# A graph-attention layer and two graph-convolution layers on 8192 nodes: the input stage worked octet by octet, with part of the edge packing moved behind the first attention turns

## The diff under test

The normalising, turning and scoring of the rows now goes octet by octet (eight blocks), with ACT copying the turned rows to SBUF and adding up their sums in the same instruction. The projection follows after the scores. The features are multiplied straight out of PSUM into a ring of 32 blocks, stored in eight parts instead of four. SN's first part and the first two loads of XR are issued inside the input stage. Only the edges of the first group are needed when the attention begins, and they are now loaded and packed by units of 1024 rows by 1024 columns: three units in the input stage, the first two loaded at once, and five at the ends of the attention's first five turns. HMAX becomes a bound instead of a largest value. The largest-feature reductions and the 64-block products for the mean are gone. The core of the diff:

```diff
+FIRST_UNITS = 3
+UNIT_KEEP_AT = {TURN * (o - FIRST_UNITS + 1) + CHUNK - 1: o for o in range(FIRST_UNITS, PLANES)}
...
     def load_tile(self, pool, T):
+
+        if T == 0:
+            pool.wait_ge(self.units_packed, 2 * PLANES)
         for c in range(STRIPS):
-            self.load_strip(pool, T, c)
-
-    def pack(self, pe, T, o):
+            pool.wait_ge(self.strips_packed, T * STRIPS + (c + 1))
+            pool.sem_inc(self.loads_waited, 1)
+            pool.dma_start(self.CA[:, c, :], self.strips[PLANES + T, c]).then_inc(self.strip_in[c], 16)
+
+    def load_unit(self, pool, o):
+        for t in range(PLANES):
+            if o > 1:
+                pool.wait_ge(self.units_packed, (0 if o == 2 else o - 1) * PLANES + t + 1)
+                pool.sem_inc(self.loads_waited, 1)
+            pool.dma_start(self.unit_place(t, o == 1), self.units[t, o]).then_inc(self.unit_in[o == 1][t], 16)
...
+    def pack_unit(self, pe, kept, turn, second=False):
+
+        words = self.PKP[:].rearrange("p n w -> p (n w)").rearrange("p (b w) -> p b w", b=PLANES)
+        for t in range(PLANES):
+            pe.wait_ge(self.unit_in[second][t], turn * 16)
+            if t == 0:
+                pe.wait_ge(self.pk_ready, kept)
+            pe.sem_inc(self.pack_waited, 1)
+            columns = self.unit_place(t, second).rearrange("p (q b) -> p b q", b=PLANES)
+            for b in range(PLANES):
+                mm = pe.matmul(words[:, b, 8 * t:8 * t + 8], columns[:, b, :], self.PW[:], start=True, stop=True)
+            mm.then_inc(self.units_packed, 1)
...
+    def keep_unit(self, act, o):
+        act.wait_ge(self.units_packed, PLANES * o + PLANES)
+        act.copy(self.PK[:, 0, PLANES * o:PLANES * o + PLANES, :].rearrange("p b w -> p (b w)"),
+                 self.PKP[:].rearrange("p n w -> p (n w)")).then_inc(self.pk_ready, 1)
...
                 sp.dma_start(XQ[:, PLANES * u:PLANES * u + PLANES, :], x_q[u]).then_inc(x_in[u], 16)
+                if u == 0:
...
+            sp.dma_start(SN[:, 0], srow_dram[:, 0:GW].unsqueeze(0).broadcast_to([P, HEADS, GW])).then_inc(s_in[0], 16)
+            for e in range(8):
+
+                sp.wait_ge(lo_done, 2 * e + 2)
+                sp.dma_start(xs_dram[2 * e:2 * e + 2].rearrange("m p x -> p m x"),
+                             X[:, e % 4 * 8:e % 4 * 8 + 8].rearrange("p (m n) i h x -> p m (n i h x)", n=CHUNK)).then_inc(xs_out[e % 4], 16)
+                if e == 3:
+                    sp.wait_ge(xs_out[0], 16)
+                    for m in range(2):
+                        sp.dma_start(XR[:, m * CHUNK:m * CHUNK + CHUNK].rearrange("p n i h x -> p (n i h x)"),
+                                     xs_dram[m]).then_inc(xr_in[m], 16)
+            for q in xs_out:
+                sp.wait_ge(q, 32)
...
+            def score(v):
+                pe.wait_ge(ht_ready, v + 1)
                 for k in range(4):
-                    mm = pe.matmul(PP[:, 2 * s + k // 2, (k % 2) * PC:(k % 2) * PC + PC],
-                                   HT[:, s, k * P:(k + 1) * P], WC[:], start=True, stop=True)
+                    mm = pe.matmul(PS[:, 4 * v + k, :], HT[:, 512 * v + k * P:512 * v + k * P + P], WA[:], start=True, stop=True)
+                mm.then_inc(scored, 1)
+
+            def project(e):
+                if e >= 2:
+                    pe.wait_ge(full, 2 * e - 2)
+                for b in range(PLANES):
+                    mm = pe.matmul(PP[:, e % 2 * 2 + b // 4, b % 4 * P:b % 4 * P + P],
+                                   HT[:, (8 * e + b) * P:(8 * e + b) * P + P], WF[:].rearrange("p h d -> p (h d)"),
+                                   start=True, stop=True)
                 mm.then_inc(projected, 1)
...
+            for v in range(16):
+                turn(v)
+                if v > 0:
+                    score(v - 1)
+                if v == 11:
+                    pe.wait_ge(packing.weights_in, 16)
+                    packing.pack_unit(pe, 1, 1)
+            score(15)
+            project(0)
+            project(1)
...
+            pe.wait_ge(sum_ready, 1)
+            pe.matmul(PT[:, 1, 0:D], SH[:], WF[:].rearrange("p h d -> p (h d)"), start=True, stop=True).then_inc(mean_ps, 1)
+            packing.pack_unit(pe, 2, 1, second=True)
+            for e in range(2, 8):
+                project(e)
+                if e == 5:
+                    packing.pack_unit(pe, 3, 2)
...
+            def rows(v):
+                act.wait_ge(norm_ready, v // 2 * 2 + 2)
+                if v >= 2:
+                    act.wait_ge(turned, v - 1)
...
+            def keep_turned(v):
+
+                act.wait_ge(turned, v + 1)
+                act.activation(HT[:, 512 * v:512 * v + 512], PT[:, v % 2, :], ACT.Copy, accum_out=HSUM[:, v:v + 1]).then_inc(ht_ready, 1)
+
+            deviations_of(0)
+            for u in range(OCT):
+                rows(2 * u)
+                if u > 0:
+                    keep_turned(2 * u - 1)
+                if u + 1 < OCT:
+                    deviations_of(u + 1)
+                rows(2 * u + 1)
+                keep_turned(2 * u)
+                if u == 6:
+                    packing.keep_unit(act, 0)
+            keep_turned(15)
+
+            act.wait_ge(below_max, 1)
+            act.activation(EB[:, 0], DT[:], ACT.Exp).then_inc(exps, 1)
+            act.activation(EB[:, 1], DT[:], ACT.Exp, scale=0.2).then_inc(exps, 1)
+            packing.keep_unit(act, 1)
+            for e in range(8):
+                act.wait_ge(full, 2 * e + 2)
+                if e >= 4:
+                    act.wait_ge(xs_out[e % 4], 16)
+                for c in range(2):
+                    act.copy(X[:, e % 4 * 8:e % 4 * 8 + 8, 0, :, c * HC:(c + 1) * HC],
+                             FULL[:, e % 2, c].rearrange("p (n h) c -> p n h c", h=HEADS)).then_inc(hi_done, 1)
+                if e == 2:
+                    act.wait_ge(row_args, 2)
+                    for c in range(2):
+                        act.activation(AB[:].rearrange("p q (h c) -> p q h c", c=2)[:, :, :, c], Y[:, c], ACT.Exp)
+            packing.keep_unit(act, 2)
...
+            pool.wait_ge(x_in[5], 16)
+            packing.load_unit(pool, 0)
+            packing.load_unit(pool, 1)
+            packing.load_unit(pool, 2)
+            pool.wait_ge(maxima, 1)
+            pool.wait_ge(feature_bound, 1)
...
+            packing.load_tile(pool, 0)
...
+            def features(e):
+
+                if e >= 2:
+                    dve.wait_ge(lo_done, 2 * e - 2)
+                dve.wait_ge(projected, e + 1)
+                rows = PP[:, e % 2 * 2:e % 2 * 2 + 2, :].rearrange("p k (q d) -> p (k q) d", d=HD)
+                factor = EB[:, :, 8 * e:8 * e + 8, :].rearrange("p c n h -> p c (n h)")
+                dve.tensor_tensor(FULL[:, e % 2, :, :, 0:HD], rows.unsqueeze(1).broadcast_to([P, 2, 8 * HEADS, HD]),
+                                  factor.unsqueeze(3).broadcast_to([P, 2, 8 * HEADS, HD]), ALU.mult).then_inc(full, 1)
+                dve.tensor_scalar(FULL[:, e % 2, :, :, HD], factor, HMAX[:], None, ALU.mult).then_inc(full, 1)
+
+            def lo_parts(e):
+                for c in range(2):
+                    dve.wait_ge(hi_done, 2 * e + c + 1)
+                    places = X[:, e % 4 * 8:e % 4 * 8 + 8, :, :, c * HC:(c + 1) * HC]
+                    dve.tensor_tensor(places[:, :, 1], FULL[:, e % 2, c].rearrange("p (n h) c -> p n h c", h=HEADS),
+                                      places[:, :, 0], ALU.subtract).then_inc(lo_done, 1)
...
+            dve.tensor_copy(WA[:], PT[:, 1, 0:2 * HEADS]).then_inc(v_sb, 1)
+            scales_of(0)
+            for u in range(1, OCT):
+                moments_of(u)
+                scales_of(u)
+            dve.wait_ge(ht_ready, 16)
+            dve.tensor_reduce(HS[:], HSUM[:], AX.X, ALU.add).then_inc(sums, 1)
+            dve.wait_ge(sums, 1)
+            dve.tensor_scalar(SH[:], ONES[:], HS[:], 1.0 / N, ALU.mult, ALU.mult).then_inc(sum_ready, 1)
+            dve.wait_ge(scored, 16)
+            dve.tensor_copy(TS[:], PS[:]).then_inc(ts_ready, 1)
...
+            for e in range(9):
+                if e < 8:
+                    features(e)
+                if e == 1:
+                    dve.tensor_scalar(Y[:, 0], YS[:], 0.8, 0.0, ALU.mult, ALU.min).then_inc(row_args, 1)
+                    dve.tensor_scalar(Y[:, 1], YS[:], -0.8, 0.0, ALU.mult, ALU.min).then_inc(row_args, 1)
+                if e >= 1:
+                    lo_parts(e - 1)
...
-            load_s(0)
             for g in range(OCT):
                 for c in range(NB // CHUNK):
-                    load_sources(g * (NB // CHUNK) + c)
+                    if g > 0 or c > 1:
+                        load_sources(g * (NB // CHUNK) + c)
...
+            for T in range(1, N // P - PLANES):
+                if T - 1 + FIRST_UNITS < PLANES:
+                    packing.load_unit(pool, T - 1 + FIRST_UNITS)
                 packing.load_tile(pool, T)
...
```

(123 more changed lines are left out.)

160 lines of the change are left out of this document (51 added, 109 removed).

## The program it belongs to

```python
h = jnp.maximum(_layernorm(x, axis=-1), 0.0)                       # x: 8192 x 128, float32
x = x + _L0_gnn_ref(h, adj, L0_gnn_W, L0_gnn_a)                    # attention, 4 heads of 32
h = jnp.maximum(_layernorm(x, axis=-1), 0.0)
x = x + _L1_gnn_ref(h, adj, w_self_0, w_neigh_0, w_self_1, w_neigh_1)

def _L0_gnn_ref(x, adj, W, a):                                     # adj: 8192 x 8192, int32
    h = jnp.einsum('ni,hid->hnd', x, W)
    s_dst = jnp.einsum('hnd,hd->hn', h, a[:, :d, 0])
    s_src = jnp.einsum('hnd,hd->hn', h, a[:, d:, 0])
    energy = jax.nn.leaky_relu(s_src[:, :, None] + s_dst[:, None, :], negative_slope=0.2)
    energy = jnp.where(adj[None] > 0, energy, NEG_INF)
    attention = jax.nn.softmax(energy, axis=-1)
    return attention @ h                                           # heads side by side

def _L1_gnn_ref(x, A, ...):                                        # twice: relu(h @ w_self.T + (A @ h) @ w_neigh.T)
```

## Where the time went without the edit

| | us |
|---|---|
| median of three runs | 2737.2 |
| the profiled execution's own time | 2736.05 |
| its span | 2734.1 |
| TensorE matmul busy | 2571.7 (94%) |
| DVE busy | 2096.4 (77%) |
| ACT busy | 1553.6 (57%) |
| GpSimd busy | 154.3 (6%) |
| mean granted TensorE clock, share of full speed | 0.977 |

### Profiler output for the unedited kernel

One profiled execution on the slowest core, in us unless ns is written; L12 is line 12 of the kernel. 1 busy time (PEld: TensorE's weight loads), 2 busy tenths in 40 slices (PEclk: granted clock), 3 DMA queues, 4 the chain that ended last, 5 costly groups with the idle time before them and its releaser, 6 DMA issues. The chain is left out here.

```text
span 2734.1 us, 114806 instructions
## 1 busy us (share of the span) xinstructions
PE 2571.7 (94%) x49985; PEld 2056.0 (75%) x49985; DVE 2096.4 (77%) x7442; ACT 1553.6 (57%) x1670; POOL 154.3 (6%) x269
## 2 busy tenths in 40 slices
PE   4659999999999999999999999599999999999999
PEld 3559999999999999999999999455444445544444
DVE  5768989989899899899899899765555555555554
ACT  3468989989899899899899899232000000000000
POOL 1101101001101111011101000000000000000000
PEclk9779999999999999999999999799999999999999
DMA  7967656666666666676566212200000000001000
GB/s 113 148 150 125 95 96 105 101 111 95 102 112 101 96 112 97 93 122 93 91 115 109 56 48 63 97 1 1 1 0 0 0 0 1 1 32 31 0 31 15
DMA packets 79298, 188.62 MB, mean 69 GB/s; under 512 B 8544, under 2 KB 17760, under 8 KB 79200
## 3 DMA queue, kind: packets, MB, share of 16 engines
q0 software_dynamic: 36864, 67.13, 26.1%
q1 hardware_dynamic: 42336, 120.41, 13.6%
HBM read 371.66 MB, written 17.17 MB: 142 GB/s over the span
## 5 line engine op out<-in xcount | busy, mean ns | idle before, releaser
L577 ACT ACTIVATE MK<-SN,TB 128x1024 fp8e5<-128x1024 f32 x1328 | 1388.2, 1146 | 23.3 <-DMA SN<-srow 23.3
L512 PE MATMUL acc<-XR,MK 128*128 128x66 f16 x32768 | 1044.4, 195 | 16.2 <-DVE MK L644 12.5
L512 PEld LDWEIGHTS acc<-XR,MK 128*128 128x128 fp8e5 x32768 | 1030.9, 98 | 19.1 <-issue 19.1
L814 PE MATMUL sum<-ED,HS 128*128 128x512 fp8e5 x4096 | 890.2, 379 | 0.7 <-DVE ED L978 0.7
L978 DVE TENSOR_SCALAR ED<-PK 128x128 uint16 (+1 forms) x4096 | 462.3, 187 | 414.5 <-PE sum L814 414.4
L814 PEld LDWEIGHTS sum<-ED,HS 128*128 128x128 f16 x4096 | 400.8, 98 | 479.0 <-issue 4.3
L638 DVE TENSOR_TENSOR MK<-MK,AU 128x2048 uint16<-128x2048 uint16 x512 | 623.7, 1218 | 40.9 <-ACT MK L577 36.8
L623 DVE TENSOR_SCALAR MK<-SN,NT 128x1024 fp8e5<-128x1024 f32 x720 | 519.7, 746 | 11.3 <-DMA SN<-srow 11.3
L512 PE MATMUL acc<-XR,AU 128*128 128x99 f16 x8192 | 402.8, 211 | 20.0 <-DMA XR<-xs 15.8
L512 PEld LDWEIGHTS acc<-XR,AU 128*128 128x128 fp8e5 x8192 | 387.0, 99 | 25.8 <-issue 18.0
L117 POOL DMA_DIRECT2D CA<-in_adj x256 | 152.3, 599 | 1329.8 <-PE PKP L132 1322.8
(11 more groups left out here) (116 smaller groups left out, 617.4 us busy)
## 6 DMA issues: line engine op xcount, KB each, us to landing
XR<-xs SPq DMA_DIRECT2D x128, 528.0 KB, 3.7
CA<-in_adj POOLq DMA_DIRECT2D x256, 256.0 KB, 10.0
SN<-srow SPq DMA_DIRECT2D x8, 2048.0 KB, 14.5
xs<-X SPq DMA_DIRECT2D x4, 2112.0 KB, 14.7
PK<-in_x SPq DMA_DIRECT2D x8, 512.0 KB, 12.0
XG<-in_x SPq DMA_DIRECT2D x8, 512.0 KB, 5.7
x<-XG SPq DMA_DIRECT2D x8, 512.0 KB, 6.7
H1T<-x SPq DMA_DIRECT2D x8, 512.0 KB, 6.6
```

The costliest lines, as they stand in the source:

```text
L512: return pe.matmul(acc[:, bank, col:col + rhs.free_size()], lhs, rhs, start=False, stop=False, skip_group_check=True)
L577: c = act.activation(MK[:, n % MASKS, h, :], SN[:, g % 2, h, :], ACT.Relu, bias=TB[:, n, h:h + 1], scale=BIG, saturate=False)
L814: mm = pe.matmul(acc[m][:], HS[:, n, part, :], edges, start=(opens and n == 0 and part == 0), stop=(n == NB - 1 and part == 1), skip_group ...
```

## Expected

The prediction took the old input stage to be a chain and the feature pass to be DVE-limited: 42 us gained, less 12 for packs and 4 of waits, about 26 gained, giving 2711 us, range 2695 to 2730.

## Measured

Change in run time: -1.3%.

The changed kernel takes 2700.72 us (median of four runs, 2698.69 to 2704.89) against 2736.97 before (also four runs): a ratio of 0.9867, 95% interval 0.9855 to 0.9879, some 36 us less. The profiled execution took 2698.69 us, its span is 2696.9.

The account below looks back on a forecast made before the run.

Parts of the forecast that it names:

- The old stage is a chain: Input stage before: ACT's row work waits for all moments until 29.80 us; the first compare waits until 160.79 for SN.
- The rows start near 12 us instead of 29.8: Input stage: first rows start near 12 us, after one octet of x and small weight loads, not after all moments.
- The row pass is limited by ACT, some 5.5 us an octet, and the factors are ready near 68: Input stage: ACT needs some 5.5 us per octet against 7 before; scores end near 58 us, factors ready near 68.
- The feature pass keeps its 40 us and its DVE limit: Input stage: the feature pass keeps its elements and DVE limit, takes about 40 us and ends near 109.
- The first compare comes near 119, 42 us earlier: End of input stage: after a smaller last store and a barrier, first compare near 119 us, about 42 earlier.
- SN and the first sources are already there: Before the attention's first compare: SN and XR are already loaded, so only a smaller last store and a barrier follow.
- Given back: 12 us of packs and 4 us of waits for the doubled loads: Attention's first five turns: five packs cost 12 us on busy TensorE; doubled adjacency loads of 22 us a turn cost 4.
- The price of a pack is its products, 36 ns each: Ends of the first five turns: 64 products at 36 ns cost 2.3 us a pack, 12 in all.
- The strongest way to the other side: First five turns: DMA overfilled, TensorE waits 7 us each, input stage gains only 30: 2754 us; slower by over 0.2%: 0.07.

## Afterwards

### Why the prediction was right, and too small

The forecast was 2711 us, faster, and the time is 2700.7. The main cause of the measured gain: the input stage ends 52 us earlier (the attention's first compare on ACT at 108.55 instead of 160.79 us), and 15 us of that are given back in the attention's first two groups.

- **The old stage is a chain.** Right. With half of the edges' bytes read there, the kernel before took 2728.0 us beside 2737.3, only 9 less, and its first compare came 8.4 us sooner: the loads filled the stage but did not set its length.
- **The rows start near 12 us instead of 29.8.** They start at 9.95. With all moments taken first the changed kernel took 2715.8 us, 14.8 more by the ratios: this start alone is worth that. With the 9.6 us that loading SN and the first sources after the barrier cost, runs of their own stand behind 24.4 us; the shorter row pass (9.0 us) and the shorter way to the first feature copy (8.1) are read from the timeline alone.
- **The row pass is limited by ACT, some 5.5 us an octet, and the factors are ready near 68.** The step was wrong in its engine and slightly high: TensorE is the limit (busy 20.00 of 20 us), at about 4.9 us an octet, because the scores' products cost it as much as a projection; ACT alone needs 4.4, as in the octets up to 21 us, where it has no idle time. The factors were ready at 62.5. How much of the shorter pass comes from the packing products and copies that left it was not tested.
- **The feature pass keeps its 40 us and its DVE limit.** Right: from the first product at 62.46 to the last difference at 101.28 it took 38.8.
- **The first compare comes near 119, 42 us earlier.** This is the term of the sum that was mis-sized: 52.2. Small shares went wrong the same way: 2 us at the start, some 3.5 up to the factors, 2 in the feature pass and 3 between its end and the first compare (7 us instead of 10). That SN and the first sources are already there was counted rightly: loaded after the barrier instead, they cost 9.6 us.
- **Given back: 12 us of packs and 4 us of waits for the doubled loads.** The total is near (15.1 measured: 12.4 in group 0 and 2.7 in group 1), but that is luck, for of its parts only the packs came near (groups count from 0, turns from 1). A turn with a pack at its end takes 26.08 us instead of 24.08, so five packs cost some 10; with the units loaded but not packed the kernel took 2690.8 us and group 0 was 6.9 us shorter. Waits for late loads did not show: none of TensorE's idle time in group 0 ends with a load, and from 160 to 200 us, in turns 2 to 4, it was busy throughout with the DMA engines at 1.06 and 1.08. In their place stand 2.2 us at half the clock in turn 2, 2.0 us in turn 6 and the 2.7 of group 1, less 2.2 us by which the first product now follows the first compare sooner. In turn 6 and group 1 no unit is packed; there TensorE is idle for 1.8 and 1.9 us in the first turn of a new loop of the program, while an instruction queue moves six and five packets, of which it moves none in the same turns of the kernel before.
- **The price of a pack is its products, 36 ns each.** Right for the whole stretch (2.2 us), wrong for a part of it: with an eighth of the products the kernel took 2699.7 us and group 0 was only 3.3 us shorter, not the 10 by which the products' time shrank, since the waits and signals and the loop's end behind them still took 1.56 of the 2.22 us.
- **The strongest way to the other side: the doubled loads overfill the DMA engines, and TensorE waits 7 us in each of five turns.** It did not happen. But the same bytes left inside the input stage do cost: with all eight units packed there, the kernel took 2743.1 us beside 2738.2 before, and its first compare came at 167.7 us, with the DMA engines full and the others idle. So, with two buffers for the units, the shorter chain would have run into the loads at once; taking five units out is what lets the order's gain through in this arrangement. The forecast had this only as a price, not as a condition of the gain.

Open are whether it is the code of a new loop that TensorE waits for in turn 6 and in group 1 (the rows fit, no run tries it), and how the 17 us of the row pass and of the way to the feature pass divide among the new order, the packing products that left and the dropped reductions.

### What to carry to other kernels

A stage that is full of transfers need not be limited by them: halve the bytes alone and look at where the stage ends. When the chain through such a stage is shortened, look again, for the transfers may be the next limit; moving those that are needed later behind work that has room for them (here DMA at 0.64) then decides whether the shorter chain pays. A count of products prices a whole pack, not a part of one: 10 us of products left out gave 3, since their waits, their signals and the loop's end stayed. A wait that a view puts down to an engine should be checked against what was needed: here that engine had finished over 10 us earlier.

### What the runs showed of the hardware

The scores' products have 8 columns and float32 operands, and TensorE took as long for them as for the projections with 128: 3.42 us for 16 instructions against 5.99 for 32, both about 0.2 us each. Beside each of them stands a weight load of 128x128 float32 (0.33 and 0.29 us in the mean), which may be the reason; no run tries it.

```profile
51.68 3.42 PE L285 MATMUL PS<-WA,HT 128*128 128x8 f32 x16
54.95 5.99 PE L292 MATMUL PP<-WF,HT 128*128 128x128 f32 x32
```

ACT's copy with a running sum costs little more than a copy: 0.58 us for 512 columns from PSUM, against 0.59 for the copies of packed units without a sum, and 0.19 us to read the sum out. The units' smaller transfers cost nothing that can be seen: the adjacency queue moved the same bytes in 41472 packets instead of 36864, for 26.3% of 2696.9 us (709) instead of 26.1% of 2734.1 (714).

On its first pass through the second and the third loop of the attention TensorE was idle for 1.8 and 1.9 us with no wait named, and an instruction queue moved six and five packets of 16 KB around these places, and none in the 75 us before the second loop.
